# Weight division moved off GpSimd, a second shared input, stores behind loads, and unread matmuls, in a three-layer decoder on one core

## The chip, the core and the metric
The kernel runs on one core of a Trainium2 chip. The core has TensorE (PE; its weight loads are listed as PEld), VectorE (DVE), ScalarE (ACT), GpSimd (POOL) and SyncE (SP), each with its own in-order queue. An engine waits on semaphores that others raise. TensorE writes to eight PSUM banks (`bank[0]` to `bank[7]`). The metric is the device time of one launch in microseconds, the median of several runs.

## The reference
Three residual layers over x of 16 batches x 256 positions x 256 features, each on a layer norm:
```python
x = x + attention(_layernorm(x))                 # rfft filter of q and k, softmax over time, wo, norm
x = x + xattn(_layernorm(x), ctx, ctx)           # recurrence over 256 positions:
#   r = decay*r + k*v;  inp = (q*r) @ Wi.T + bi;  gate = sigmoid(inp @ Wg.T + bg)
#   state = tanh((gate*state + (1-gate)*inp) @ A.T + inp @ Bm.T);  out = state @ Wo.T + bo
x = x + ffn(_layernorm(x))
#   scores = softmax(x @ gate_w.T); top 2 of 8 experts, weights normalised,
#   an expert keeps its first 1280 tokens
#   y = sum over kept experts of weight * (silu(x @ we_gate.T) * (x @ we_up.T)) @ we_down.T
#   sh = (silu(x @ ws_gate.T) * (x @ ws_up.T)) @ ws_down.T      (512 hidden features)
#   return y + sh
```

## The kernel before
**Attention** takes the first 268 us and is not touched.

**Recurrence** (`recurrence`, L700 to L1133). The 256 positions are cut into NS = 16 spans of T = 16 steps; 16 batches stand beside each other. A step's chain goes round three engines: TensorE multiplies the blended state by A, cut into f16 parts (L1089: 12 matmuls on the high part, 4 on the low), ScalarE takes tanh (L980), VectorE forms gate*state and its parts (L878 to L881), and TensorE has the next step. In between, each engine has pieces of other spans in its queue, in an order written out by hand in `turn(n, q)`. On TensorE, span n's turn carries the projection of span n-1 (L1008, steps 0 to 3), the router's scores of n-2 (L1079, steps 4 to 7), the input sums of n+2 (L1032, steps 4 to 7), gate sums of n+2 (L1054, steps 10 to 12), sums of span n+1 (L1019, L1025, steps 0, 2, 8 to 15) and transposes. In the last two spans (14 and 15) the pieces for n+1 and n+2 fall away; behind them, turns 16 and 17 hold only what is left of spans 14 and 15: the projection, VectorE's residual and norm, transposes (L1071), ScalarE's copy (L939) and scores. `keep_warm(n)` (L1092) issues n matmuls whose result nobody reads; it is called in the lead-in turns, ahead of the first step, only. A matmul with plain f32 operands, as those, is two records in the trace.

**Feed-forward** (`ffn`). A block of its own, entered by all engines together at 603.3 us. The operands of its matmuls are split into two fp32r parts, high (a copy) and low (operand minus high), and three products are taken (`three_products`). It has two stages.

*Routing and shared experts* (`route_and_share`, `shared_experts`). For each of 16 pieces i of 256 tokens: `x_high` (ScalarE, L1229) and `x_low` (VectorE, L1234) split the input, `gate_up` for h = 0, 1 (TensorE, 24 matmuls each, L1207), tanh (ScalarE, L1242), `gated` (VectorE, two operations, L1253 and L1255), `hidden_high` and `hidden_low` (L1248, L1260), `down` (24 matmuls, L1222) and `add` into `resid` (VectorE, L1265). There is one x_hi and one x_lo, so `x_high(i+1)` waits until both `gate_up(i)` are done. `gate_up(i, h)` also waits for `gated` of two halves before (its banks). On VectorE the first three pieces are woven into the routing (L1457 to L1500), a chain in which each operation waits for the one before: softmax, two maxima, `picked`, a scan, counts and slots. After `slots_of(0)` GpSimd begins 64 indirect DMAs that copy token rows to `dispatched` (L1427). Before that it divides the weights of the first two experts (`divide`: three casts, L1325, and three subtractions, L1329). SyncE's queue: small tables and expert weights, then the stores of the pieces in pairs, eight DMAs a pair (`store(i)`, L1387, waits for `add` of both), then the routed experts' loads.

*Routed experts* (`routed_experts`). Eight experts of 1280 slots are 40 groups g of 256; ten groups, two experts, are a turn, with j the group in it. For each group: load of the rows and of their weights and destinations (SyncE, L1549 and L1552), 4 transposes (L1606), `x_high` (ScalarE, L1669) and `x_low` (VectorE, L1711), `gate_up` (24 matmuls, L1622), tanh (L1692), two gated operations (L1722, L1724), `hid_hi` (L1696) and `hid_lo` (L1726), `down` of the group before (12 matmuls, L1637), `weigh` (ScalarE, two halves, L1679) into one of five outputs, and `send` (GpSimd, two indirect DMAs that add to `out`, L1578). `send` waits for both halves; at each fifth group it also waits until all former sends have landed. After the fifth group GpSimd divides the weights of an expert two further on. SyncE's third load of rows stands behind the stores of the last pair of pieces.

## Time and profile before
| | |
|---|---|
| runs, median (lowest to highest) | 972.02 us (971.41 to 972.28), 3 runs |
| profiled execution | 976.35 us, of it 974.5 us from the first to the last instruction (span) |
| mean granted TensorE clock | 0.956 |
| busy in the span | PE 883.9 us, DVE 628.4, ACT 415.0, POOL 374.4 |
| recurrence's steps end, feed-forward begins | 591, 603 us |
| shared experts without a gap on PE | 634 to 752 us |
| routed experts without a gap on PE | 773 to 950 us |
| last matmul, last send begins, end | 956, 967, 974.5 us |

Times in the rows are us from the span's start. A timeline's row gives the start, the duration, the engine, the line and the operation, how many of it were merged, and in brackets how long the engine stood idle before it and whom it waited for. A matmul's duration includes its way through the array, so starts tell how long it holds TensorE. PEclk is the granted clock, 1.00 being 2.4 GHz.

### The profile page before, as it was taken

To read this page: it belongs to the slowest core of one execution; us is meant where nothing else is said; L and a number is where in the kernel's file an instruction comes from. 1 tells how busy PE (TensorE), PEld (TensorE's weight loads), DVE (VectorE), ACT (ScalarE), POOL (GpSimd) and SP (SyncE) were. 2 spreads that over 40 slices of the span, in tenths; PEclk is the share of its full clock that TensorE was granted. 3 is DMA by queue.
4 is the path that set the end of the run, shared out by engine and by line. 5 is a ranking of instruction groups with operands and counts; after the bars stand their busy time and mean duration, and the time that the engine had idled before them with its cause. 6 is when DMAs were issued, how large, how long until landed. Compare 5 with 4: busy or idle time off the path is not lost. (4 is left out here: it accounts for less than half of the span.)

```text
span 974.5 us, 25077 instructions
## 1 busy us (share of the span) xinstructions
PE 883.9 (91%) x9114; PEld 787.6 (81%) x9129; DVE 628.4 (64%) x1868; ACT 415.0 (43%) x993; POOL 374.4 (38%) x388
## 2 busy tenths in 40 slices
PE   1769999999889999999999986799999799999991
PEld 1557777777677888888888875799999799999991
DVE  5537887887745767777777654975666365556650
ACT  1345666656343344344443422233333255555541
POOL 4114334443430010010010000577740178888876
PEclk9998999999998999999999965899999899999996
DMA  4389300000020001001000002034323467677544
GB/s 149 97 269 411 136 14 19 22 22 22 33 66 2 24 24 46 24 22 43 22 22 24 13 13 68 28 120 146 126 88 60 105 132 135 126 136 137 98 66 48
DMA packets 77964, 76.84 MB, mean 79 GB/s; under 512 B 20538, under 2 KB 74062, under 8 KB 76622
## 3 DMA queue, kind: packets, MB, share of 16 engines
q1 hardware_dynamic: 62692, 58.14, 20.1%
q0 software_dynamic: 14592, 17.33, 9.7%
q8 instruction: 40, 0.66, 0.3%
q10 hardware_dynamic: 618, 0.54, 0.2%
q14 instruction: 22, 0.18, 0.1%
HBM read 34.94 MB, written 38.93 MB: 76 GB/s over the span
## 5 line engine op out<-in xcount | busy, mean ns | idle before, releaser
L1578 POOL DMA_INDIRECT out<-tok,slot_beside x80 | 126.5, 1581 | 85.5 <-ACT tok L1679 65.3
L1089 PEld LDWEIGHTS bank<-blend_hi,a_part 128*128 128x128 f16 x3072 | 103.6, 97 | 43.1 <-DVE blend_hi L878 32.8
L1089 PE MATMUL bank<-blend_hi,a_part 128*128 128x16 f16 x3072 | 117.1, 170 | 7.4 <-DVE blend_hi L878 7.2
L980 ACT ACTIVATE state<-bank 128x32 f32<-128x32 f32 x256 | 50.5, 197 | 170.9 <-PE bank L1089 168.4
L878 DVE TENSOR_TENSOR blend_hi<-gate,state 128x32 f16<-128x32 f32 x256 | 49.3, 193 | 77.3 <-ACT state L980 75.6
L795 POOL TENSOR_SCALAR ve_in<-mv_in 128x2 f32<-128x2 f32 x16 | 3.5, 217 | 225.4 <-DVE mv_in L837 225.4
L1427 POOL DMA_INDIRECT dispatched<-tok,slot_rank x64 | 66.3, 1036 | 29.7 <-issue 19.2
L1089 PE MATMUL bank<-blend_lo,a_part 128*128 128x16 f16 x1024 | 64.0, 171 | 0.0
L337 POOL TENSOR_TENSOR ctx_sq<-tok 128x512 f32 (+1 forms) x16 | 16.6, 1039 | 103.8 <-DVE sums_all L526 78.9
L881 DVE TENSOR_TENSOR blend_lo<-blend,blend_hi 128x32 f16<-128x32 f32 x256 | 49.1, 192 | 8.9
L602 PE MATMUL bank<-fwd,xn 128*128 128x256 f32 x128 | 34.1, 414 | 21.0 <-DVE xn L455 21.0
L1696 ACT ACTIVATE shared_hid_hi<-tok 128x512 fp32r<-128x512 f32 x40 | 25.3, 632 | 59.1 <-DVE tok L1724 59.1
L1726 DVE TENSOR_TENSOR shared_hid_lo<-tok,shared_hid_hi 128x512 fp32r<-128x512 f32 x40 | 31.9, 798 | 28.0 <-ACT shared_hid_hi L1696 28.0
L1722 DVE SCALAR_TENSOR_TENSOR tok<-tok,bank 128x512 f32<-128x512 f32 x40 | 27.5, 688 | 33.2 <-ACT tok L1692 33.2
L1248 ACT ACTIVATE shared_hid_hi<-shared_h 128x512 fp32r<-128x512 f32 x32 | 20.2, 632 | 65.1 <-DVE shared_h L1255 65.1
L879 DVE TENSOR_TENSOR blend<-gate,state 128x32 f32<-128x32 f32 x256 | 47.5, 185 | 0.0
L602 PEld LDWEIGHTS bank<-fwd,xn 128*128 128x128 f32 x128 | 25.2, 208 | 26.4 <-DVE xn L455 12.0
L1008 PE MATMUL bank<-wxo_t,state 128*128 128x256 f32 x128 | 45.1, 439 | 0.0
L1032 PE MATMUL bank<-ret,wi_t 128*128 128x256 f32 x128 | 43.5, 430 | 1.5 <-DVE ret L824 1.5
L1089 PEld LDWEIGHTS bank<-blend_lo,a_part 128*128 128x128 f16 x1024 | 43.8, 97 | 0.0
L1025 PE MATMUL bank<-rest,a_half 128*128 128x256 f32 x128 | 43.0, 419 | 0.0
L1692 ACT ACTIVATE tok<-bank 128x512 f32<-128x512 f32 x40 | 23.9, 598 | 38.9 <-PE bank L1622 38.9
(301 smaller groups left out, 2822.7 us busy)
## 6 DMA issues: line engine op xcount, KB each, us to landing
dispatched<-zeros SPq DMA_DIRECT2D x10, 1088.0 KB, 15.4
tok<-dispatched SPq DMA_DIRECT2D x40, 256.0 KB, 2.9
resid<-in_x SPq DMA_DIRECT2D x16, 256.0 KB, 2.7
tok<-in_ctx_t SPq DMA_DIRECT2D x2, 2048.0 KB, 12.0
x_after_attention<-resid SPq DMA_DIRECT2D x16, 256.0 KB, 2.1
resid<-x_after_attention SPq DMA_DIRECT2D x16, 256.0 KB, 2.7
tok<-xf SPq DMA_DIRECT2D x16, 256.0 KB, 2.5
out<-resid SPq DMA_DIRECT2D x64, 64.0 KB
```

The source lines that it names most:

```text
L602: last = nc.tensor.matmul(bank[0][:, m * S:(m + 1) * S], xn[:, k, m * P:(m + 1) * P], fwd[:, k, :], start=(k == 0), stop=(k == SB - 1))
L878: nc.vector.tensor_tensor(blend_hi[:, :, :], gate[q][:, :, t, :], before, ALU.mult).then_inc(hi_ready, 1)
L879: nc.vector.tensor_tensor(blend[:, :, :], gate[q][:, :, t, :], before, ALU.mult).then_inc(blended, 1)
L881: nc.vector.tensor_tensor(blend_lo[:, :, :], blend[:, :, :], blend_hi[:, :, :], ALU.subtract).then_inc(lo_ready, 1)
L980: nc.scalar.activation(state[q][:, :, t, :], acc[q][:, :, t, :], ACT.Tanh, scale=1.0 / (A_UP * UP)).then_inc(tanh_done, 1)
L1008: nc.tensor.matmul(out, state[q][:, k, s * (T // SB):(s + 1) * (T // SB), :], w["wxo_t"][:, k, :], start=(k == 0), stop=False)
L1025: nc.tensor.matmul(acc[q][:, n].rearrange("p t b -> p (t b)"), a_half[:, k, n * P:(n + 1) * P], rest[q][:, k, :], start=False, stop=False, ...
L1032: last = nc.tensor.matmul(in_i[:, n * W:(n + 1) * W], w["wi_t"][:, k, n * P:(n + 1) * P], ret[:, k, :], start=(n == 0 and k == 0), stop=Fa ...
L1089: last = nc.tensor.matmul(acc[q][:, m, t, :], a_part[i][:, k, m * P:(m + 1) * P], operand[:, k, :], start=False, stop=False, skip_group_ch ...
L1427: nc.gpsimd.indirect_dma_start(out=dispatched, out_offset=bass.IndirectOffsetOnAxis(slot[k][:, n:n + 1], 0), in_=rows_all[:, n, :], in_off ...
L1578: nc.gpsimd.indirect_dma_start(out=rows_out, out_offset=bass.IndirectOffsetOnAxis(beside[:, j, k, 1:2].bitcast(U32), 0), in_=yo[j % ECH][: ...
L1726: nc.vector.tensor_tensor(flat(hid_lo[q][:, :, :]), tile, flat(hid_hi[q][:, :, :]), ALU.subtract).then_inc(hid_lo_ready, 1)
```

## The change
1. In the recurrence `keep_warm` also runs behind a step's matmuls: 2 calls at steps 4 to 7 and 10 of span 14, 2 at steps 4 to 15 of span 15, 12 in turn 16 before the last transposes, 2 in turn 17 before the last scores. In front of the shared experts TensorE gets 6 unread calls on the identity.
2. The shared experts get two x_hi and x_lo; each turn begins with the split of the next input, which waits for the `gate_up` of two inputs before. In the routing, the cast of the destinations, the wait for the tables and ScalarE's copy of the masks stand further back.
3. GpSimd divides only the first two experts, behind the 64 dispatches. For the others, ScalarE (`high`) and VectorE (`low`) each take one of the three matrices in groups j = 1, 2, 3 (the turn's second expert) and 6, 7, 8 (the next turn's first).
4. SyncE: the first two loads of rows stand before the stores of pieces 12 and 13, the third behind these, and the fifth behind those of 14 and 15.
5. `send` waits for each half by itself; the very last `down` writes its second half to `bank[0]`, so ScalarE can take the first one earlier.

Parts of the diff:
```diff
+                warm_down = {(NS - 2, t): 2 for t in (4, 5, 6, 7, 10)}
+                warm_down.update({(NS - 1, t): 2 for t in range(4, T)})
+                warm_down.update({(NS, 8): 12, (NS + 1, 0): 2})
...
-                            keep_warm(warm_up.get((n, t), 0))
+                            keep_warm(warm_up.get((n, t), 0), out_y)
                         if here(n):
                             step(n, q, t)
+                        if isinstance(n, int):
+                            keep_warm(warm_down.get((n, t), 0), in_i)
...
-                for i in range(0, B - 2, 2):
+                for i in range(0, B - 4, 2):
...
-    x_hi = sb("shared_x_hi", [P, KB, S], F32R)
-    x_lo = sb("shared_x_lo", [P, KB, S], F32R)
+    x_hi = [sb(f"x_hi{q}", [P, KB, S], F32R) for q in range(2)]
+    x_lo = [sb(f"x_lo{q}", [P, KB, S], F32R) for q in range(2)]
...
-    def x_high(act, i, first):
+    def x_high(act, i, q, first):
         if not first:
-            act.wait_ge(up_done, i * 2)
+            act.wait_ge(up_done, i * 2 - 2)
             act.sem_inc(waited, 1)
-        nc.scalar.activation(x_hi[:, :, :], xt_all[:, :, i, :], ACT.Copy).then_inc(x_hi_ready, 1)
-
-    def x_low(dve, i):
+        nc.scalar.activation(x_hi[q][:, :, :], xt_all[:, :, i, :], ACT.Copy).then_inc(x_hi_ready, 1)
+
+    def x_low(dve, i, q):
         dve.wait_ge(x_hi_ready, i + 1)
         dve.sem_inc(waited_dve, 1)
-        nc.vector.tensor_tensor(x_lo[:, :, :], xt_all[:, :, i, :], x_hi[:, :, :], ALU.subtract).then_inc(x_lo_ready, 1)
+        nc.vector.tensor_tensor(x_lo[q][:, :, :], xt_all[:, :, i, :], x_hi[q][:, :, :], ALU.subtract).then_inc(x_lo_ready, 1)
...
     def act_turn(act, i, q, first=False, early=False, last=False):
+        if not last:
+            x_high(act, i + 1, 1 - q, first)
         tanh(act, i, 0, first)
         hidden_high(act, i, q, 0, early)
-        if not last:
-            x_high(act, i + 1, False)
         tanh(act, i, 1, first)
         hidden_high(act, i, q, 1, early)
 
     def dve_turn(dve, i, q, last=False):
 
+        if not last:
+            x_low(dve, i + 1, 1 - q)
         gated(dve, i, 0)
         hidden_low(dve, i, q, 0)
-        if not last:
-            x_low(dve, i + 1)
         gated(dve, i, 1)
...
+    def high(act, turn, q, name):
+
+        act.wait_ge(loaded[q], turn * 48 + 48)
+        act.sem_inc(waited, 1)
+        nc.scalar.activation(held[q][0][name][:, :, :], raw[q][name], ACT.Copy).then_inc(hi_ready, 1)
+
+    def low(dve, turn, q, n, name):
+        dve.wait_ge(hi_ready, turn * 6 + (q * 3 + n + 1))
+        dve.sem_inc(waited, 1)
+        nc.vector.tensor_tensor(held[q][1][name][:, :, :], raw[q][name], held[q][0][name][:, :, :], ALU.subtract).then_inc(lo_ready, 1)
...
+        shared.act_turn(act, 0, 0, first=True, early=True)
         act.wait_ge(loaded, 48)
         nc.scalar.activation(masks[:, :, :], masks_f[:, :, :], ACT.Copy).then_inc(masks_ready, 1)
-        shared.act_turn(act, 0, 0, first=True, early=True)
...
+        for _ in range(6):
+            nc.tensor.matmul(bank[1][:, 0:P], ident[:, :], ident[:, :], start=True, stop=True)
...
-        for q in range(2):
-            experts.divide(pool, 0, q)
...
+        for q in range(2):
+            experts.divide(pool, 0, q)
...
-                if isinstance(turn, int) and turn == 0 and j == 2:
-                    routing.store(sp, B - 2)
+                if isinstance(turn, int) and turn == 0 and j in (2, 4):
+                    routing.store(sp, B - 6 + j)
...
-            pool.wait_ge(y_ready, turn * (PAIR * 2) + (j * 2 + 2))
             if j % ECH == 0:
                 if isinstance(turn, int) and turn == 0 and j == 0:
                     pool.wait_ge(routing.stored, 16 * (B // 2) * TT)
                 else:
                     for b in range(ECH):
                         pool.wait_ge(sent[b], turn * 64 + j // ECH * 32)
-            pool.sem_inc(waited, 1)
             for k in range(2):
+                pool.wait_ge(y_ready, turn * (PAIR * 2) + (j * 2 + k + 1))
+                pool.sem_inc(waited, 1)
                 nc.gpsimd.indirect_dma_start(out=rows_out, out_offset=bass.IndirectOffsetOnAxis(beside[:, j, k, 1:2].bitcast(U32), 0),
...
-                if more and j % ECH == ECH - 1:
-                    pool.wait_ge(down_done, turn * PAIR + (j + 1))
-                    pool.sem_inc(waited, 1)
-                    experts.divide(pool, turn + 1, j // ECH)
...
+                sums = bank[0] if end and s == 1 else bank[6 + q]
                 products = [(lhs[:, m, s * P:(s + 1) * P], rhs[:, m, :]) for lhs, rhs in three_products((hid_hi[q], hid_lo[q]), (hi["down"], lo["down"])) for m in range(KB)]
                 for n, (lhs, rhs) in enumerate(products):
-                    last = nc.tensor.matmul(bank[6 + q][:, s * E:(s + 1) * E], lhs, rhs, start=(n == 0), stop=(n == len(products) - 1))
+                    last = nc.tensor.matmul(sums[:, s * E:(s + 1) * E], lhs, rhs, start=(n == 0), stop=(n == len(products) - 1))
+                if end and s == 0:
+                    last.then_inc(half_done, 1)
...
+                if j in (1, 2, 3) and not start:
+                    experts.high(act, turn, 1, MATRICES[j - 1])
+                if j in (6, 7, 8) and more:
+                    experts.high(act, turn + 1, 0, MATRICES[j - 6])
...
+                if j in (1, 2, 3) and not (isinstance(turn, int) and turn == 0):
+                    experts.low(dve, turn, 1, j - 1, MATRICES[j - 1])
+                if j in (6, 7, 8) and more:
+                    experts.low(dve, turn + 1, 0, j - 6, MATRICES[j - 6])
```

TensorE's queue in span 14, one step before and behind the first scores. Before:
```order
L1089 MATMUL bank<-blend_hi,a_part 128x16 [waits blend_hi_ready]
L1089 MATMUL bank<-blend_hi,a_part 128x16 x11
L1089 MATMUL bank<-blend_lo,a_part 128x16 [waits blend_lo_ready]
L1089 MATMUL bank<-blend_lo,a_part 128x16 x3
L1079 MATMUL bank<-gate_t,xt 128x8 [waits lg_ready,xt_ready]
L1089 MATMUL bank<-blend_hi,a_part 128x16 [waits blend_hi_ready]
```

and now:
```order
L1090 MATMUL bank<-blend_hi,a_part 128x16 [waits blend_hi_ready]
L1090 MATMUL bank<-blend_hi,a_part 128x16 x11
L1090 MATMUL bank<-blend_lo,a_part 128x16 [waits blend_lo_ready]
L1090 MATMUL bank<-blend_lo,a_part 128x16 x3
L1096 MATMUL bank<-wxo_t 128x256 x2
L1080 MATMUL bank<-gate_t,xt 128x8 [waits lg_ready,xt_ready]
L1090 MATMUL bank<-blend_hi,a_part 128x16 [waits blend_hi_ready]
```

L1096 is the line of `keep_warm`; its two calls stand between the step and the score, and so does every such pair of steps 4 to 7 (later ones stand straight ahead of the next step or of its transposes).

SyncE's queue where the shared experts end (L1387 and L1404 are the stores; `tok<-dispatched` and `slot_beside<-dispatched` are a group's load). Before:
```order
L1387 DMA out<-resid 16x4x256 [waits sh_added]
L1387 DMA out<-resid 16x4x256 x7
L1549 DMA tok<-dispatched 128x2x256 [waits sent]
L1552 DMA slot_beside<-dispatched 128x2x2
L1549 DMA tok<-dispatched 128x2x256
L1552 DMA slot_beside<-dispatched 128x2x2
L1387 DMA out<-resid 16x4x256 [waits sh_added]
L1387 DMA out<-resid 16x4x256 x7
L1549 DMA tok<-dispatched 128x2x256 [waits et_done]
L1552 DMA slot_beside<-dispatched 128x2x2
L1549 DMA tok<-dispatched 128x2x256 [waits et_done]
L1552 DMA slot_beside<-dispatched 128x2x2
```

and now:
```order
L1404 DMA out<-resid 16x4x256 [waits sh_added]
L1404 DMA out<-resid 16x4x256 x7
L1568 DMA tok<-dispatched 128x2x256 [waits sent]
L1571 DMA slot_beside<-dispatched 128x2x2
L1568 DMA tok<-dispatched 128x2x256
L1571 DMA slot_beside<-dispatched 128x2x2
L1404 DMA out<-resid 16x4x256 [waits sh_added]
L1404 DMA out<-resid 16x4x256 x7
L1568 DMA tok<-dispatched 128x2x256 [waits et_done]
L1571 DMA slot_beside<-dispatched 128x2x2
L1568 DMA tok<-dispatched 128x2x256 [waits et_done]
L1571 DMA slot_beside<-dispatched 128x2x2
```

The stores ahead of the first load were those of pieces 12 and 13 and are those of 10 and 11; those ahead of the third load were of 14 and 15 and are of 12 and 13.

VectorE's queue from the start of the feed-forward (`wi_t`, `a_t`, `bm_t` are buffers of the routing; `tok<-dest` is the cast of the destinations). Before:
```order
L1457 TENSOR_REDUCE top<-logits 128x32
L1458 TENSOR_TENSOR a_t<-logits,top 128x256 [waits route_steps]
L1234 TENSOR_TENSOR shared_x_lo<-sums_all,shared_x_hi 128x512 [waits route_steps,sh_x_hi_ready]
L1461 CAST tok<-dest 128x32x8 [waits route_loaded]
L1463 TENSOR_REDUCE total<-wi_t 128x32 [waits exp_done,route_steps]
L1464 RECIPROCAL top<-total 128x32 [waits route_steps]
L1465 TENSOR_TENSOR wi_t<-wi_t,top 128x256 [waits route_steps]
L1466 TENSOR_REDUCE best<-wi_t 128x32 [waits route_steps]
L1446 TENSOR_TENSOR a_t<-wi_t,best 128x256 [waits route_steps]
L1447 TENSOR_TENSOR a_t<-a_t,per_expert 128x256 [waits route_steps]
L1448 TENSOR_REDUCE top<-a_t 128x32 [waits route_steps]
L1449 TENSOR_TENSOR bm_t<-a_t,top 128x256 [waits route_steps]
```

and now:
```order
L1476 TENSOR_REDUCE top<-logits 128x32
L1477 TENSOR_TENSOR a_t<-logits,top 128x256 [waits route_steps]
L1240 TENSOR_TENSOR x_lo<-sums_all,x_hi 128x512 [waits route_steps,sh_x_hi_ready]
L1480 TENSOR_REDUCE total<-wi_t 128x32 [waits exp_done]
L1481 RECIPROCAL top<-total 128x32 [waits route_steps]
L1482 TENSOR_TENSOR wi_t<-wi_t,top 128x256 [waits route_steps]
L1240 TENSOR_TENSOR x_lo<-sums_all,x_hi 128x512 [waits route_steps,sh_x_hi_ready]
L1485 TENSOR_REDUCE best<-wi_t 128x32 [waits route_loaded]
L1465 TENSOR_TENSOR a_t<-wi_t,best 128x256 [waits route_steps]
L1466 TENSOR_TENSOR a_t<-a_t,per_expert 128x256 [waits route_steps]
L1467 TENSOR_REDUCE top<-a_t 128x32 [waits route_steps]
L1468 TENSOR_TENSOR bm_t<-a_t,top 128x256 [waits route_steps]
```

The cast and its wait for `route_loaded` have left the third place; the low part of the second input stands in the row of the softmax.

## Rows read from the trace of the kernel before
**Rows 1.** Windows: start:end, length, busy us of PE, PEld, DVE, ACT, POOL, PEclk, DMA, GB/s.
```profile
561.20:574.90 13.70, 12.93 (x170) 10.59 (x170) 7.31 (x38) 2.49 (x11) 0.92 (x2) 0.50 0.07 22
...
581.70:595.30 13.60, 10.41 (x160) 8.12 (x158) 6.90 (x34) 3.38 (x12) 0.97 (x2) 0.50 0.07 22
...
634.20:752.50 118.30, 118.30 (x984) 118.16 (x984) 74.90 (x114) 41.49 (x70) 65.78 (x64) 1.00 0.36 109
...
772.70:950.00 177.30, 177.30 (x1503) 177.12 (x1502) 107.26 (x150) 91.81 (x188) 147.01 (x107) 1.00 0.64 116
```

**Rows 2.** Timeline of PE, steps of spans 13 and 14: start, us, matmuls, idle before.
```profile
544.59 0.45 PE L1089 MATMUL bank<-blend_hi,a_part 128*128 128x16 f16 x12
...
545.75 0.45 PE L1089 MATMUL bank<-blend_hi,a_part 128*128 128x16 f16 x12
...
559.48 0.46 PE L1089 MATMUL bank<-blend_hi,a_part 128*128 128x16 f16 x12 [0.29 <-DVE blend_hi L878]
...
559.92 0.37 PE L1079 MATMUL bank<-gate_t,xt 128*128 128x8 f32 x2
...
560.58 0.46 PE L1089 MATMUL bank<-blend_hi,a_part 128*128 128x16 f16 x12 [0.29 <-DVE blend_hi L878]
...
563.56 0.51 PE L1089 MATMUL bank<-blend_hi,a_part 128*128 128x16 f16 x12
...
565.45 0.51 PE L1089 MATMUL bank<-blend_hi,a_part 128*128 128x16 f16 x12
```

**Rows 3.** Timeline of PE, unread calls of `keep_warm` before the recurrence.
```profile
267.75 7.14 PE L1095 MATMUL bank<-wxo_t 128*128 128x256 f32 x32 [1.18 <-PEq L266]
```

**Rows 4.** Timelines of PE and of DVE, end of the recurrence.
```profile
591.43 2.05 PE L1008 MATMUL bank<-wxo_t,state 128*128 128x256 f32 x4
...
599.12 1.11 PE L1071 MATMUL bank<-ident,xf 128*128 128x128 f32 x4 [2.79 <-DVE xf L867]
...
595.58 0.76 DVE L847 TENSOR_TENSOR resid<-bank,resid 128x256 f32<-128x256 f32 x2 [4.80 <-PE bank L1010]
```

**Rows 5.** PE's waits from 603 us, timelines of DVE and PE in the routing.
```profile
PE bank L1207 <- DVE shared_x_lo L1234: 7.6, 3, 3.8
...
606.64 0.30 DVE L1461 CAST tok<-dest 128x256 uint32<-128x256 f32 x1 [1.56 <-DMA masks_f<-in_before]
...
614.80 1.75 DVE L1234 TENSOR_TENSOR shared_x_lo<-sums_all,shared_x_hi 128x512 fp32r<-128x512 f32 x1
...
630.67 0.42 DVE L1492 TENSOR_TENSOR a_t<-a_t,wg_t 128x256 f32<-128x256 f32 x1
...
634.19 0.50 PE L1207 MATMUL bank<-shared_x_hi,ws_gate_t_hi 128*128 128x256 f32 x2 [1.08 <-DVE shared_h L1255]
```

**Rows 6.** PE's waits, SP's timeline, chain of waits (start, us, what), at the passage.
```profile
PE bank L1606 <- DMA slot_beside<-dispatched: 6.5, 2, 5.7
...
758.56 4.66 SPq L1387 DMA_DIRECT2D out<-resid  x8
...
763.74 2.58 DMA slot_beside<-dispatched
...
771.23 1.44 PE bank L1637 x12
```

**Rows 7.** POOL and ACT timelines at the end; line L1578 (duration ns min/median/max).
```profile
966.81 1.56 POOL L1578 DMA_INDIRECT out<-tok,slot_beside  x1 [0.30 <-issue]
...
953.02 0.82 ACT L1679 ACTIVATE tok<-bank,slot_beside 128x256 f32<-128x256 f32 x2
...
L1578 POOL DMA_INDIRECT out<-tok,slot_beside x80: 1539/1567/2053, 775.6 to 966.8; - x80
```

**Rows 8.** Timelines of DVE and PE, two groups of the routed experts.
```profile
907.39 0.69 DVE L1711 TENSOR_TENSOR slots_x_lo<-bank,slots_x_hi 128x512 fp32r<-128x512 f32 x1 [0.52 <-ACT slots_x_hi L1669]
...
909.76 0.48 PE L1622 MATMUL bank<-slots_x_hi,expert_gate_hi 128*128 128x256 f32 x2
...
914.47 0.48 PE L1622 MATMUL bank<-shared_x_hi,expert_gate_hi 128*128 128x256 f32 x2
```

More of the change, by code:

```diff
@@ L1471, in vector @@
         shared.hidden_low(dve, 0, 0, 0)
-        shared.x_low(dve, 1)
         first_of_best(1, place)
@@ L1481, in vector @@
         shared.hidden_low(dve, 0, 0, 1)
+        shared.x_low(dve, 2, 0)
+        shared.gated(dve, 1, 0)
+        chain(v.tensor_copy(row_dest, over_experts(dest0[:, :])))
         chain(v.tensor_tensor(total[:, :], best[0][:, :], best[1][:, :], ALU.add))
```

63 lines of the change are left out of this document (32 added, 31 removed).

## The prediction
> **What bounds the kernel now.** I read the page first, then the windows with the granted clock, then the waits and the chain of waits, then the timelines of single engines. The page shows TensorE busy nearly throughout, so most stages are bound by it, and a change pays only where it stands idle or at the lower clock. In the shared experts after 634 us and in the routed experts from 772.7 to 950 us it is busy without a gap at the full clock [rows 1]: work moved between other engines gives nothing there as long as it stays hidden. What is left lies in four places: the last two spans of the recurrence, of which 13.7 and 13.6 us are granted 0.5, that is 1.2 GHz [rows 1]; the routing, where VectorE makes TensorE wait [rows 5]; the passage from shared to routed experts, where TensorE waits for a transfer [rows 6]; and the tail, where GpSimd still sends for a dozen us after TensorE's last matmul [rows 7].
>
> **Recurrence, 48 unread calls (10 in span 14, 24 in span 15, 14 behind it): +2.3 us.** One call of `keep_warm` is two matmul records. 32 of them took 7.14 us at full clock [rows 3], 0.22 each, so 0.44 a call and 0.87 a pair. At half clock a pair would be 1.75. A light step (score only) starts at 559.48, TensorE is free at 559.92, and the next begins at 560.58 [rows 2]: 0.44 of work and 0.66 of waiting for ScalarE and VectorE, period 1.10. A pair does not fit into 0.66. With the pair and the score (0.22) the step takes 0.44+0.87+0.22 = 1.53, without the score 1.35 with a change of operand.
> - Span 14: four steps with a score, 4 x 0.45 = +1.8 us. Its steps 8 to 15 then run at full clock. A step with two input sums and a rest sum takes 1.89 at half clock (563.56 to 565.45) and 1.16 at full clock (544.59 to 545.75) [rows 2]. By such starts the eight take 9.25 us with the pair in step 10, against 11.96 now, and the first of span 15 gives 0.25: -2.95. Span 14 ends 1.1 us earlier in all.
> - Span 15: 4 x 0.45, then six steps of 1.35 against 1.12, one of 1.55 against 1.12, and the last pair (0.87 and the transposes) stands right in front of the projection: +1.8+1.4+0.45+0.65 = +4.3. So the projection starts at 594.5 instead of 591.43 [rows 4].
> - The projection at full clock takes 2.1 us instead of the 4.1 from 591.43 to where VectorE can begin: VectorE is 1.1 late in all.
> - Behind it are the scores of span 14 (0.9), then 12 calls, 5.2 us. They hold TensorE until 602.6. The transposes they stand before could start 3.5 us after the projection's end, as now (599.12 [rows 4]), so at 600.1. The 12 calls delay them by 2.5 us. Transposes and scores at full clock give 1.3 back; the last two calls lie beside ScalarE's copy. The recurrence ends 1.1+2.5-1.3 = 2.3 us later.
> Bounds: -1.5 (the 12 calls fit the wait and only the clock shows) and +7 (the clock drops once more in span 14's steps 11 to 13, which get no call, and the pairs behind run at 1.75).
>
> **Routing: -7.4 us.** Now VectorE waits until 606.64 for the masks, in front of a cast nobody needs yet [rows 5]. `x_low(1)` waits for TensorE to leave the single input, and then runs 1.75 us, beside GpSimd's division, where one of this size takes 0.69 elsewhere [rows 5, 8]. TensorE waits 7.6 us in all for that low part [rows 5]. With two inputs, the cast moved back and GpSimd silent, I lay VectorE's new order end to end from the same start of the block (603.3). An operation of 256 elements costs 0.42 and a gap, 0.45 [rows 5]; one of 512 costs 0.65 pipelined, a gated pair 1.35. First low part done 605.1; three steps, second low part, five steps: 609.3; gated 610.7; two steps, low, four steps, gated: 615.4; `picked`, scan and two: 617.7; low, third low part, gated: 620.3; cast, four steps, low: 622.4; seven steps: 625.4; gated: 626.8. TensorE's fifth `gate_up`, from which on it has no gap, waits for that one; it starts at 634.19 now [rows 5]. TensorE itself reaches it at 624.4, having waited 1.6 us before the fourth. 634.2-626.8 = 7.4. The six unread identity calls run while TensorE waits for the first low part, so they cost nothing; if the clock is low there, the first `gate_up` takes some 2 us more and 1.5 reach VectorE. Bounds -5 (the low clock lasts through the first three `gate_up` and some operations stretch beside DMAs) and -9 (`picked` and the scan, which I took at 0.45 and 1.0 undisturbed, and all gaps are at their shortest).
>
> **Passage: -8.0 us.** SyncE issues eight stores of the last pair in 4.66 us from 758.56, and only then the third load, whose second part lands at 763.74+2.58 = 766.3 [rows 6]. TensorE waits 6.5 us in two pieces, 5.7 the longer [rows 6]. After the change the first two loads stand ahead of the stores of pair 12, so they are there long before 752.5; the third goes out once the first transposes are done (753.1) and lands at 756. TensorE then does the last shared `down` from 753.95 (VectorE's add before it), `gate_up(0)` to 759.7, transposes and `gate_up(1)` to 763.1, `down(0)` from 763.2; it starts at 771.23 now [rows 6]. What is late next is the load behind the last stores: issued 762.4, landed 765.9, needed at 769.4. Bounds -5.7 and -8.5.
>
> **Routed experts: 0.** ScalarE gets one copy (0.6) and VectorE one subtraction (0.69) in six of ten groups of 4.71 us (909.76 to 914.47 [rows 8]), both in front of the next input's parts. VectorE's `x_low` starts at 907.39 and ends at 908.08, TensorE takes it at 909.76 [rows 8]: 1.68 of slack. The copy delays `x_high` by 0.55 and the subtraction another 0.65: 1.2 late, covered. Without cover the excess would be paid 18 times. Bounds 0 and +5.
> Of the port that VectorE and GpSimd might fight for, the rows show both sides: a subtraction of two SBUF tensors took 1.75 us beside GpSimd's division [rows 5], while the 80 sends, all among such subtractions, have a median of 1567 ns and a longest of 2053 [rows 7]. By the Trainium skill (SBUF — State Buffer, section "Who interferes with whom") a VectorE instruction with two SBUF inputs contends with a GpSimd instruction that reads SBUF, and the second to issue blocks wholly; that speaks against giving VectorE 18 more such subtractions. By it each could hold one send up for its 0.7 us, 12.6 us of GpSimd's time over the stage, and the sum would still not move, since GpSimd then has room; by the rows it is 0.5 us now and then.
>
> **Tail: -7.7 us.** A send costs 1.56+0.30 [rows 7], ten a group of five are 18.6 of 23.6 us. Each division cost GpSimd some 7 us more, and that made the queue late: its last send starts at 966.81, though ScalarE wrote the last but one pair at 953.02 [rows 7]. Without divisions the send of that pair starts at 953.4 and four follow each other: 953.4, 955.3, 957.1, 959.0. The last starts 7.8 us earlier; 0.1 I leave to the wait for all landings in front of each fifth group. The last half sent early gives nothing, since GpSimd is the later one there. Bounds -5 and -9.
>
> **Sum.** +2.3-7.4-8.0+0-7.7 = -20.8. The profiled execution took 976.35 (span 974.5, 1.85 around it): 955.5. The median of the runs is 4.33 below the profiled one, so 951.2.
>
> **Rivals.**
> 1. The unread matmuls cost much more: the clock drops all the same between them, and each pair costs 1.75. Eight steps +1.3 and seven +1.05 make 18, of which perhaps a third is hit: +6 over my sum, 957. For it: steps 11 and 12 stay light. Against: a pair leaves hardly a gap in TensorE's stream.
> 2. They cost nothing, as the calls overlap the waits and the first `gate_up` profits more: 947.5. For it: 2.8 us without any matmul ahead of 599.12 [rows 4]. Against: 0.87 does not fit into 0.66.
> 3. The tail does not shrink: the waits for landings in front of each fifth group, or the sends themselves, keep GpSimd behind. TensorE comes 13 us earlier and the end follows by less: 7.7 lost, 959. Against: 18.6 of 23.6 us.
> 4. The other side, slower: the divisions reach TensorE. Place: ScalarE waits for the weights' load at the head of its queue, with `x_high` behind it, and VectorE behind ScalarE. Price: 18 times what exceeds 1.68 us. The gains are used up when each matrix makes `x_low` 1.68+1.16 = 2.8 late instead of 1.2; at 3 us it is 975. For it: both engines take their queue in order. Against: each load is issued two groups (9 us) ahead.
> 5. The change does not do what it says, in that GpSimd's division of the first two experts, now behind the 64 dispatches, comes late for the first routed group. The 64 dispatches take 65.8+63 x 0.30 = 84.7 us [rows 1, 7], from 626 to 711, the division some 13 more: 724, needed at 757.
>
> **How the numbers follow.** Forecast 0.60, rival 1 0.16, rival 2 0.14, rival 3 0.06, rival 4 and 5 together 0.04. The forecast's own range, from the terms' bounds taken half way, is 947 to 956; with rivals 1 and 2 it becomes 944 to 958.5. 0.2% (1.9 us) is about what a measurement of this kernel can tell from no change. All but rival 4 are faster by far more: faster 0.95, same 0.02, slower 0.03.
>
> **What would show it.** In the changed profile: granted 1.0 through the last two spans, light steps with a start every 1.5 us; the recurrence's end 2 to 3 us later; TensorE without a gap from 23.5 us after the routing's start; no wait of over 1 us for `slot_beside`; TensorE full in the routed experts with a group in 4.7 us; GpSimd idle between sends, its last send about 2 us after ScalarE's last scaling. Wrong it would be by half clock in the last spans, by TensorE waiting for `x_lo` in the routed experts, or by a row of sends without a gap to the end.

## The result

The changed kernel is faster: median 957.94 us of 4 runs (955.74 to 961.50), against 972.15 of 4 runs of the kernel before (971.41 to 976.56). The ratio is 0.984, with a 95% interval of 0.981 to 0.987. The prediction was 951.2 us with a range of 944.0 to 958.5: the direction was right and the time lies 0.6 us inside the upper end. The kernel is 6.7 us slower than the forecast. By medians the gain is 14.2 us; between the two profiled executions (976.35 and 957.73) it is 18.6, against 20.8 by the sum.

The windows of the changed kernel's profile, in the columns of [rows 1], show the clock first:

```profile
556.00:580.00 24.00, 23.59 (x382) 19.91 (x381) 13.75 (x73) 6.53 (x25) 1.50 (x2) 1.00 0.04 14
580.00:604.00 24.00, 23.46 (x249) 20.45 (x248) 9.63 (x45) 4.64 (x15) 2.04 (x5) 1.00 0.07 23
...
628.00:632.00 4.00, 4.00 (x23) 4.00 (x24) 3.86 (x8) 1.57 (x3) 3.16 (x3) 0.65 0.19 70
...
772.00:940.00 168.00, 168.00 (x1418) 167.81 (x1416) 107.71 (x160) 95.40 (x194) 111.92 (x71) 1.00 0.66 120
```

The last two spans of the recurrence, where stretches of 13.7 and 13.6 us were granted 0.5 [rows 1], now run at 1.0, the 2.4 GHz level. The routed experts keep TensorE busy for all of 168 us. But there is a stretch at 0.65 around 630 us, which no step of the prediction had.

TensorE's timeline shows where that one begins, and what the unread calls (L1096, four records are one pair) make of a light step:

```profile
556.45 1.11 PE L1096 MATMUL bank<-wxo_t 128*128 128x256 f32 x4
557.39 0.28 PE L1080 MATMUL bank<-gate_t,xt 128*128 128x8 f32 x2
557.53 0.45 PE L1090 MATMUL bank<-blend_hi,a_part 128*128 128x16 f16 x12
...
559.02 0.45 PE L1090 MATMUL bank<-blend_hi,a_part 128*128 128x16 f16 x12
...
625.13 0.40 PE L1213 MATMUL bank<-x_hi,ws_up_t_lo 128*128 128x256 f32 x2
627.96 0.51 PE L1213 MATMUL bank<-x_hi,ws_gate_t_hi 128*128 128x256 f32 x2 [2.42 <-DVE shared_h L1261]
...
629.32 0.63 PE L1213 MATMUL bank<-x_hi,ws_gate_t_lo 128*128 128x256 f32 x2
```

A light step starts every 1.49 us, against 1.10 in [rows 2]. The `gate_up` that the prediction calls the fifth (counting the halves it is the sixth, that of the third input's second half; below it keeps the name of the prediction) starts at 627.96, where it started at 634.19 [rows 5]. TensorE stood idle in front of it, and 1.4 us after it starts a pair of its matmuls takes 0.63 instead of 0.40: the granted clock has fallen. That costs 1.5 us (experiment 5) which the forecast did not hold.

Of TensorE's waits (in all, times, longest) from 600 us to the end these are the rows:

```profile
PE bank L1213 <- DVE shared_h L1261: 3.9, 2, 2.4
PE bank L1650 <- DVE shared_hid_lo L1749: 2.3, 2, 2.1
PE bank L1422 <- PEq L766: 0.5, 1, 0.5
PE bank L1228 <- DVE resid L1271: 0.5, 1, 0.5
PE bank L1213 <- DVE x_lo L1240: 0.2, 1, 0.2
```

The 7.6 us for the shared input's low part [rows 5] have shrunk to 0.2, and the 6.5 us for `slot_beside` [rows 6] are gone. The wait for VectorE's product `shared_h` has grown: before, it was the 1.08 us in front of 634.19 [rows 5]. SyncE's timeline shows why the transfer is no longer late: each load goes out ahead of the stores that stood before it.

```profile
728.19 0.43 SPq L1568 DMA_DIRECT2D tok<-dispatched  x1
...
740.36 3.62 SPq L1404 DMA_DIRECT2D out<-resid  x8
748.24 0.40 SPq L1568 DMA_DIRECT2D tok<-dispatched  x1
...
752.98 4.35 SPq L1404 DMA_DIRECT2D out<-resid  x8
```

ScalarE's scalings (L1698) of the last pair but one, in its timeline, and then GpSimd's last sends in its own:

```profile
941.23 0.82 ACT L1698 ACTIVATE tok<-bank,slot_beside 128x256 f32<-128x256 f32 x2
```

```profile
942.57 1.55 POOL L1597 DMA_INDIRECT out<-tok,slot_beside  x1 [0.92 <-ACT tok L1698]
944.42 1.55 POOL L1597 DMA_INDIRECT out<-tok,slot_beside  x1 [0.30 <-issue]
946.27 1.55 POOL L1597 DMA_INDIRECT out<-tok,slot_beside  x1 [0.30 <-issue]
948.13 1.55 POOL L1597 DMA_INDIRECT out<-tok,slot_beside  x1 [0.30 <-DMA out<-tok,slot_beside]
```

The last send starts at 948.13, where it was 966.81 [rows 7], and GpSimd now waits for ScalarE ahead of the fourth from the end. The sends themselves take as long as they did [rows 7], though VectorE now makes 18 more subtractions beside them (duration in ns, min/median/max):

```profile
L1597 POOL DMA_INDIRECT out<-tok,slot_beside x80: 1539/1549/2057, 762.4 to 948.1; - x80
```

### The profile page after: what moved, and what is told of

Its sections match the earlier page's. It is cut to its first block and busy times, and to the rows that moved or that the text cites. A ratio compares the mean times of both kernels' runs of the same rounds, so it can differ in the third digit from the quotient of the medians.

```text
span 955.8 us, 25418 instructions
## 1 busy us (share of the span) xinstructions
PE 890.6 (93%) x9237; PEld 794.4 (83%) x9237; DVE 632.1 (66%) x1886; ACT 424.5 (44%) x1011; POOL 338.3 (35%) x352
## 5 line engine op out<-in xcount | busy, mean ns | idle before, releaser
L1749 DVE TENSOR_TENSOR shared_hid_lo<-tok,shared_hid_hi 128x512 fp32r<-128x512 f32 x40 | 27.7, 694 | 28.0 <-ACT shared_hid_hi L1715 28.0
L1009 PE MATMUL bank<-wxo_t,state 128*128 128x256 f32 x128 | 42.8, 419 | 0.0
L1745 DVE SCALAR_TENSOR_TENSOR tok<-tok,bank 128x512 f32<-128x512 f32 x40 | 27.5, 687 | 18.6 <-ACT tok L1711 18.6
L629 PE MATMUL bank<-wqk_hi,fxt_hi 128*128 128x512 f32 x64 | 25.5, 479 | 15.3 <-DVE bias_parts L493 15.3
```

## The experiments

Since executions differ by some us long before any edit takes effect, I read each profile by the distances between five points: A, the start of span 14's step 4, the first with an unread pair (556.00 in the changed kernel); B, VectorE's first reduction of the routing (603.85); C, the fifth `gate_up` (627.96); D, the first routed `down` (758.62); E, the end of the span (955.8). Every entry is a difference of two starts in a timeline, in us. The medians are those of each run's executions; the kernel before, run beside them on four chips, had medians of 974.62 (the runs 1 to 4), 976.45 (5 to 8), 974.44 (9 to 11) and 976.07 (12).

| run | A at | A to B | B to C | C to D | D to E | A to E | median |
|---|---|---|---|---|---|---|---|
| before | 557.27 | 46.07 | 30.85 | 136.87 | 203.4 | 417.2 | 972.15 |
| 1 before again | 558.12 | 44.51 | 31.41 | 137.85 | 203.1 | 416.9 | 974.86 |
| changed | 556.00 | 47.85 | 24.11 | 130.66 | 197.2 | 399.8 | 957.94 |
| 5 changed again | 556.83 | 48.85 | 24.04 | 129.19 | 197.2 | 399.3 | 958.58 |
| 2 no calls | 556.32 | 44.50 | 25.48 | 130.61 | 197.2 | 397.8 | 956.04 |
| 3 GpSimd divides | 557.01 | 48.75 | 24.29 | 129.18 | 204.3 | 406.5 | 964.71 |
| 4 stores first | 554.25 | 47.82 | 24.04 | 135.79 | 197.6 | 405.3 | 965.98 |
| 6 one input | 554.80 | 47.81 | 24.65 | 129.36 | 197.2 | 399.0 | 957.66 |
| 7 division first | 556.54 | 47.81 | 29.65 | 129.17 | 197.2 | 403.9 | 963.57 |
| 8 calls only | 555.33 | 47.84 | 31.24 | 135.78 | 204.3 | 419.2 | 978.19 |

From A on, the change is worth 17.1 to 17.9 us (two profiles of each kernel). A itself lies anywhere from 553.16 to 559.29 in the 14 profiles of this case, in no relation to the edits that I can see.

**1. The kernel before, once more.**

> The kernel before once more, unchanged, for the spread of its executions. Theory A (the 4.33 us that I carried over from the profiled execution to the median belong to one slow draw of the kernel before, not to every kernel): the profiled execution of this run lies within 1.5 us of the median, at 971 to 973, and the half clock of its early recurrence lasts another time than the 6.83 us of the first. Rival B (a profiled execution is always some 4 us above the median, and the changed kernel's 957.73 was the lucky one): 976 again.

The median of 12 executions was 974.86, from 972.21 to 976.82, and the profiled one was the 976.82. Theory A's number, a profiled execution within 1.5 us of the median, missed, and rival B's 976 came. But rival B's rule, a profiled execution always above the median, does not hold: the changed kernel's profiled executions took 957.73 and, in run 5, 958.01, next to medians of 957.94 and 958.58; that of run 4 lies 4.6 below its median, that of run 12 5.0 above. What the run showed instead is that the 972.02 from which I took the 4.33 us was the odd number: every later comparison gave the kernel before 974.4 to 976.5.

**2. The changed kernel without the unread calls.**

```
-                warm_down = {(NS - 2, t): 2 for t in (4, 5, 6, 7, 10)}
-                warm_down.update({(NS - 1, t): 2 for t in range(4, T)})
-                warm_down.update({(NS, 8): 12, (NS + 1, 0): 2})
+                warm_down = {}
```

> The changed kernel without the 48 unread calls of the recurrence; the six identity calls stay. Theory A (my steps, as the two traces bear them out: the calls cost 1.8 us in the recurrence and give the first gate_up its full clock, worth 1.5 us at most behind it): within 2 us of the changed kernel's 957.9, from 956 to 959. The last two spans are granted 0.5 again and the block behind the recurrence starts some 2 us earlier than with the calls. Rival B (the missing part of the forecast gain was eaten by these calls): 952 or less.

956.04 us (954.43 to 959.92; ratio to the kernel before 0.981, interval 0.979 to 0.984). Its windows:

```profile
556.00:580.00 24.00, 21.25 (x363) 17.15 (x362) 14.01 (x74) 6.85 (x26) 0.93 (x2) 0.83 0.04 13
580.00:604.00 24.00, 16.80 (x192) 14.20 (x189) 12.16 (x51) 6.04 (x17) 2.35 (x6) 0.57 0.13 37
```

The clock is at 0.57 again, and the block behind the recurrence still starts 3.3 us earlier (A to B 44.50 against 47.85). Some 1.4 us come back in the routing, for one thing as the six identity calls now run at half clock (the first `gate_up` starts 2.55 us after B instead of 1.80). Without them the kernel is 1.5 to 2.0 us shorter from A to E. So by the profiles the calls cost some 2 us, and did not eat 6: theory A, though the block starts 3.3 us earlier and not 2. The medians do not confirm the 2 us: with the calls the ratio is 0.982 (run 5), without them 0.981, each against the kernel before beside it.

**3. GpSimd divides again.** `experts.high` and `experts.low` leave ScalarE and VectorE, and the routed part of GpSimd has its old lines:

```
+                if more and j % ECH == ECH - 1:
+                    pool.wait_ge(down_done, turn * PAIR + (j + 1))
+                    experts.divide(pool, turn + 1, j // ECH)
```

> The changed kernel with the routed experts' division back on GpSimd (ScalarE's and VectorE's copies and subtractions removed; the first two experts still behind the 64 dispatches). Theory A (GpSimd's queue sets the tail; the routed groups themselves are hidden either way): TensorE's end stays within 1 us, the last send starts 6 to 8 us later, 964 to 966. Rival B (ScalarE's and VectorE's new work costs the groups something that the tail's gain conceals): TensorE's last group ends over 1 us earlier than in the changed kernel. Rival C (division gave nothing either way): 958.

964.71 us (961.95 to 966.97; ratio 0.990, interval 0.988 to 0.992): 6.1 to 6.8 above the changed kernel. GpSimd's end:

```profile
944.59 1.56 POOL L1597 DMA_INDIRECT out<-tok,slot_beside  x1 [0.30 <-ACT tok L1705]
946.45 1.56 POOL L1597 DMA_INDIRECT out<-tok,slot_beside  x1 [0.30 <-issue]
...
955.78 1.56 POOL L1597 DMA_INDIRECT out<-tok,slot_beside  x1 [0.30 <-issue]
```

A row of sends with only the gap of issue between them, to the end. D to E is 7.1 us longer. TensorE's last matmul starts 184.98 us after D (944.21), in the changed kernel 184.92 (943.54): the groups cost the same whoever divides. Theory A holds (the last send starts 7.65 us later); B and C fall.

**4. Stores first.**

```
-                for i in range(0, B - 4, 2):
+                for i in range(0, B - 2, 2):
...
-                if isinstance(turn, int) and turn == 0 and j in (2, 4):
-                    routing.store(sp, B - 6 + j)
+                if isinstance(turn, int) and turn == 0 and j == 2:
+                    routing.store(sp, B - 2)
```

> The changed kernel with the old order of the sync queue: stores of pair 12 ahead of the first two loads, stores of pair 14 ahead of the third load. Theory A (the passage's whole gain comes from the order of the loads): two waits of TensorE for slot_beside come back, 6 us together, and the time is 964 to 966. Rival B (part of the passage's gain comes from the silent GpSimd or from elsewhere, or the tail takes a later start up, since GpSimd sets the end): 960 to 963.

965.98 us (961.42 to 967.54; ratio 0.991, interval 0.989 to 0.993). The wait is back, as the first row of TensorE's waits from 600 to 770 us says:

```profile
PE bank L1618 <- DMA slot_beside<-dispatched: 4.9, 2, 4.5
```

C to D is 5.1 to 6.6 us longer than in the two profiles of the changed kernel, and nothing is given back behind it (D to E 197.6). By the medians it is 7.4 to 8.0; the profiled execution, 961.42, was the fastest of its six, so the profile shows the smaller loss. The mean granted clock of the six points the same way: 0.973 in the two of 961.4 and 961.6 us, 0.967 to 0.971 in the four of 965.3 to 967.5; where in these four it was lower no profile shows. The order of the queue carries the passage's gain, 5.1 to 6.6 of 6.2 to 7.7 us. Part of the loss is clock: TensorE is granted 0.66 in 760 to 770 us of the kernel before, and 0.73 in 750 to 760 us of this run, around these waits, and 1.0 throughout the passage of the changed kernel.

**5. The changed kernel, once more.**

> The changed kernel once more, unchanged, on one chip with the next three. Theory A (29 executions of the kernel before had a median near 974.7, not 972.15, so the change is worth more than the first comparison said): median 956 to 959, 16 to 18 us below the kernel before. Rival B (the median moves up with that of the kernel before): 960 and 14 us below.

958.58 us (956.91 to 959.48), 17.9 below the kernel before; ratio 0.982, interval 0.980 to 0.983. Theory A. Its profile has no low clock behind the gap of 2.42 us before C, which is there all the same: C to D is 129.19, against 130.66. The same gap of 2.42 us stands in the profiles of runs 2, 3 and 4 too, and the clock fell behind it in run 2 and not in the others: in two of five. So the 1.5 us come in some executions and not in others, in a gap that is always there.

It has another low stretch, one that the first profile of the changed kernel lacks:

```profile
568.00:572.00 4.00, 3.82 (x62) 3.18 (x60) 2.54 (x12) 0.79 (x4) 0.00 (x0) 0.78 0.08 26
572.00:576.00 4.00, 4.00 (x58) 3.01 (x58) 1.46 (x9) 0.94 (x4) 0.00 (x0) 0.79 0.14 46
```

It begins in the steps of span 14 that get no call, and A to B is 1.0 us longer for it, here and in run 3.

**6. One shared input.** `x_high` and `x_low` are back at their old places, on one tile:

```
-            act.wait_ge(up_done, i * 2 - 2)
+            act.wait_ge(up_done, i * 2)
...
-        shared.x_low(dve, 1, 1)
         dve.wait_ge(loaded, 48)
...
         shared.hidden_low(dve, 0, 0, 0)
+        shared.x_low(dve, 1, 1)
```

> The changed kernel with a single shared input again: `x_high` and `x_low` at their old places, waiting for TensorE to leave the one tile. The masks' cast, the order of the rest and the silent GpSimd stay. Theory A (by VectorE's order in the trace, the fifth `gate_up` waits for `gated(1, 1)` at 627.96 with either, and the loop behind has room): TensorE waits 1 to 2 us before the third and before the fourth pair's input, but the fifth starts within 1 us of the changed kernel's; 957 to 960. Rival B (the second input carries the routing's gain, as my prediction named it first): 5 us slower, 962 to 964.

957.66 us (955.86 to 958.79), the same as run 5 beside it (ratios to the kernel before 0.981, 0.979 to 0.983, and 0.982). TensorE's waits from 600 to 640 us:

```profile
PE bank L1213 <- DVE x_lo L1240: 3.1, 3, 1.8
PE bank L1213 <- DVE shared_h L1261: 1.1, 1, 1.1
```

TensorE waits for the low part again, 1.8 and 1.1 us, and then only 1.1 instead of 2.4 for the product in front of C. B to C is 0.6 us longer. The second input gives the routing next to nothing: what it saves is waited for at the next place. Theory A; rival B falls.

**7. The division in front of the dispatches.** `experts.divide(pool, 0, q)` for both `q` stands ahead of the loop with the 64 indirect DMAs, as in the kernel before.

> The changed kernel with GpSimd's division of the first two experts in front of the 64 dispatches again, beside VectorE's routing steps. Theory A (part of the routing's gain is that VectorE's operations with two SBUF inputs are no longer stretched, 1.75 against 0.69 us): the fifth `gate_up` starts 2 to 5 us later, 960 to 963. Rival B (only `x_low` is touched, once): under 1 us, 958.

963.57 us (962.28 to 967.0; ratio 0.988, interval 0.986 to 0.990), 5.0 above run 5. B to C is 5.5 us longer and all else as it was; VectorE works from B to C with no pause over 0.2 us in either kernel, so what lengthens its operations moves C. VectorE's timeline in that run, and then one row of GpSimd's:

```profile
614.43 1.43 DVE L1466 TENSOR_TENSOR a_t<-a_t,per_expert 128x256 f32<-128x256 f32 x1
615.90 0.42 DVE L1467 TENSOR_REDUCE top<-a_t 128x32 f32<-128x256 f32 x1
...
618.02 0.69 DVE L1261 SCALAR_TENSOR_TENSOR shared_h<-shared_h,bank 128x512 f32<-128x512 f32 x1
...
622.59 1.25 DVE L1497 CAST total_bf<-wxo_t 128x256 bf16<-128x256 f32 x1
```

```profile
615.54 1.44 POOL L1335 TENSOR_TENSOR expert_up_lo<-ws_up_t,expert_up_hi 128x512 fp32r<-128x512 f32 x1
```

In the changed kernel the first of these took 0.42 and the cast 0.29. The reduction and the operation with one input from a bank are untouched beside the same division. The Trainium skill (SBUF — State Buffer, section "Who interferes with whom") has it so: a VectorE operation with two SBUF inputs shares a port with a GpSimd operation that reads SBUF, a reduction never does, and casts may. The trace agrees in all four rows of VectorE. Theory A, a little over its 2 to 5 us in B to C and over its 963 in time.

**8. The calls alone, in the kernel before.** The table `warm_down` of experiment 2 and its use, nothing else.

> The kernel before with nothing but the 48 unread calls of the recurrence. Theory A (they cost 2 us net in the changed kernel, as its variant without them showed; here the second `gate_up` waits for VectorE anyhow): 0.5 to 2.5 us slower than the kernel before, 975 to 977, with both spans granted 1.0. Rival B (in the kernel before they pay, as its first `gate_up` runs at half clock): 1 us or more faster, 973.5 or less.

978.19 us, 12 runs (975.51 to 982.74), against 976.45 beside it: ratio 1.002, interval 1.001 to 1.004. By themselves the calls make the kernel 1.7 us slower. A to B is 47.84 and the clock 1.0 in both windows; the late start is not won back behind it. The difference is theory A's, though by its interval it may be anything from 1 to 4 us; the time lies over its 977, as the kernel before stood at 976.45 here.

**9 and 10. A version that does better: the gap before C.** VectorE's product `gated(1, 1)` moves ahead of the steps that give the slots; run 10 leaves out the unread calls as well.

```
         shared.hidden_low(dve, 1, 1, 0)
+        shared.gated(dve, 1, 1)
         dve.wait_ge(counted, 1)
...
         slots_of(0)
-        shared.gated(dve, 1, 1)
```

> The changed kernel with VectorE's `gated(1, 1)` moved ahead of the seven steps that give the first rank's slots (3.0 us), so that TensorE finds its bank free. Theory A (TensorE waits 2.42 us before the fifth `gate_up` for that operation alone, in five profiles alike, and nothing behind it is later than needed): that wait goes, and all behind comes 2 to 2.5 us earlier, with the low clock behind it gone where it came: 955 to 956.5. Rival B (the dispatches start 1.4 us later and the delay comes out in the passage or the tail): 957 to 959.

> Both edits at once: `gated(1, 1)` early and no unread calls in the recurrence. Theory A (the gains of 2.0 to 2.5 each stand in different places and add up): 953 to 954.5. Rival B (they share one limit, VectorE's chain through the routing): 955.5 or more.

955.53 us (953.22 to 957.68) and 955.98 us (955.36 to 956.98). The first looks like theory A's number, but the profile does not bear it out. TensorE's waits from 600 to 650 us in run 9:

```profile
PE bank L1228 <- DVE resid L1271: 2.0, 1, 2.0
PE bank L1213 <- DVE shared_h L1261: 1.7, 2, 1.5
```

The 2.42 us before the fifth `gate_up` are gone and 1.97 stand before `down(1)`, for VectorE's `add(0)`, which is queued behind all slot steps. B to D is 153.21 us, against 153.23 in run 5 and 154.77 in the changed kernel with the clock's fall. In run 10 it is 155.71, against 156.09 in run 2 without the move. So the edit gives 0 to 0.5 us. The rest of run 9's lower median is not of its making as far as can be seen: the kernel before stood 2.0 us lower on this chip too, and the ratio, 0.981, is that of run 5 within its interval. For run 9 both theories missed: rival B looked for the loss in the dispatches, it lies in `add(0)`. For run 10 rival B's number came, and the medians of runs 10 and 2 are the same. Runs 9 and 10 ran on one chip and differ in the unread calls alone: with them 955.53, without 955.98. By the medians the pairs cost nothing here, where the profiles from A to E give them 0.8 us (398.2 against 397.4), the one without having the clock's fall.

**11. One unread call instead of two.**

```
-                warm_down = {(NS - 2, t): 2 for t in (4, 5, 6, 7, 10)}
-                warm_down.update({(NS - 1, t): 2 for t in range(4, T)})
-                warm_down.update({(NS, 8): 12, (NS + 1, 0): 2})
+                warm_down = {(NS - 2, t): 1 for t in (4, 5, 6, 7, 10)}
+                warm_down.update({(NS - 1, t): 1 for t in range(4, T)})
+                warm_down.update({(NS, 8): 7, (NS + 1, 0): 2})
```

> `gated(1, 1)` early, one unread call (0.44 us) instead of two in each step of the last two spans, and 7 instead of 12 behind the projection. Theory A (one call fits the 0.66 us of waiting in a light step, so it costs nothing, and if the clock stays at 1.0 the heavy steps, the projection and the last scores run faster): light steps keep a period of 1.1, the recurrence's last part takes 3 to 5 us less than without calls, 950 to 952. Rival B (with single calls the granted clock falls to 0.5 all the same, and a call of 0.87 no longer fits): light steps of 1.3 to 1.5 us, 955 to 957.

948.95 us (946.94 to 949.60; ratio 0.974, interval 0.972 to 0.976), 6.6 below run 9 on the same chip. Rows of TensorE's timeline, and then the windows:

```profile
557.25 0.46 PE L1090 MATMUL bank<-blend_hi,a_part 128*128 128x16 f16 x12
...
557.69 0.68 PE L1096 MATMUL bank<-wxo_t 128*128 128x256 f32 x2
558.20 0.28 PE L1080 MATMUL bank<-gate_t,xt 128*128 128x8 f32 x2
558.35 0.46 PE L1090 MATMUL bank<-blend_hi,a_part 128*128 128x16 f16 x12
```

```profile
556.00:580.00 24.00, 23.64 (x405) 19.90 (x404) 15.13 (x78) 6.95 (x27) 1.50 (x2) 0.93 0.04 14
580.00:596.00 16.00, 16.00 (x178) 12.42 (x177) 7.99 (x37) 4.19 (x13) 1.88 (x4) 1.00 0.08 28
```

A light step with one call starts every 1.10 us (557.25, 558.35), the period that it had without any [rows 2], and the clock stays at 1.0 but for one short stretch, at 568 to 572 us, again in steps of span 14 without a call. A to B is 41.02 us: 6.8 less than with pairs, 3.5 less than without calls. The share of each edit follows from the rows: eight light steps less 0.39 each are 3.1 us, the steps without a score 1.35 less 1.10, seven times, 1.8, and five calls less behind the projection 2.2 (3.27 us for them instead of 5.43): 7.1 in all, for the 6.8 of A to B. Against run 10, the same kernel without calls on the same chip, one call is worth 7.0 us by the medians and 6.4 from A to E (391.0 against 397.4): 3.5 of these in the recurrence and 3.0 from B to D, where run 10 has its first `gate_up` and the stretch behind `add(0)` at the lower clock. Theory A; the time is a little below its 950 to 952.

**12. The sums early too.** Run 11 with `hidden_low(1, 1, 1)` and `add(0)` ahead of `slots_of(0)`.

> The last kernel (one call, `gated(1, 1)` early) with VectorE's `hidden_low(1, 1, 1)` and `add(0)` also moved ahead of the slots of both ranks (2.2 us). Theory A (TensorE's new wait of 1.97 us before `down(1)` is for that add; once it is gone, TensorE reaches the seventh `gate_up` 0.8 us before VectorE, whose work up to there is unchanged, has its gated product): 1.0 to 1.3 us faster, 947 to 948.5, with one wait of about 0.8 us left. Rival B (VectorE's whole chain from the block's start to the loop is the limit, so any order gives the same): 948.5 to 949.5, the wait of 2 us only moved.

947.35 us, 5 runs (946.82 to 952.36), ratio 0.971, interval 0.969 to 0.973. B to D is 152.14 us against 152.73 in run 11: 0.6 won, where I had said 1.0 to 1.3. TensorE's first row of waits from 596 to 650 us:

```profile
PE bank L1213 <- DVE shared_h L1261: 2.7, 2, 1.4
```

The wait of 2 us has gone to the next `gate_up`, where 1.32 of it remain, for a product that VectorE gives after the slots. The interval overlaps that of run 11, so by time alone the two cannot be told apart. VectorE's work from B to the shared loop is what seems to limit here, more than any one place in its order: most of rival B. No run shortens that work to test it.

## Why the prediction was right, and where it was wrong

The sign and the four places were right, and each of their sizes within 2 us. That the time lies inside the stated range is luck: the range of the forecast itself ended at 956, and it was widened to 958.5 for rival 1, which did not occur; the 1.9 us above 956 came from a step that no rival named, the first below. Step by step, with run 5 as the second profile of the changed kernel:

- **The profiled execution against the median: this step failed, and it is the largest part of the miss.** I took 4.33 us off the sum because the median of the three runs shown lay that far below the profiled execution. The kernel before later had medians of 974.4 to 976.5, so 976.35 was an ordinary, slowish execution and 972.02 a low group. The changed kernel's profiled execution stood at its median. The sum without that step gives 955.5, 2.2 below the profiled 957.73; the gain by the later medians is 17.9 (run 5), for the 20.8 of the sum.
- **Recurrence, +2.3: too low.** The periods came out as worked out: 1.49 for a light step with a pair (1.53), 1.35 for one without a score (1.35). A to B grew by 1.8 against the first profile, but that had an execution with 46.07 where three others without calls had 44.5. Against these it is 3.3, and 4.3 where a stretch at half clock fell in (runs 3 and 5; my bound of +7 named about the place, steps 11 to 13 of span 14, and it costs 1.0). Of the 1.0 that 2.3 falls short of 3.3, half lies in front of the projection, which starts 3.7 us later from A (36.94 against 33.3) where I had 3.1, and half behind it: I took the old projection at half clock to its end, as in rows 4, but in the three other profiles its second half ran faster, 1.24 to 1.28 us instead of 1.91, so 0.3 came back where I had 0.8. Rival 1 (the pair costs 1.75) did not occur. Of rival 2 the profiles show nothing, the calls costing 1.5 to 2.0 us over the whole kernel (run 2), though its first half, that they cost nothing, is what the medians of runs 9 and 10 say.
- **Routing, -7.4: B to C fell by 6.7, and by 7.4 between the second profiles (31.41 and 24.04).** The chain on VectorE was laid out in the right order; `picked` took 1.33 us where I took 0.45, and the scan 0.69 where I took 1.0. What was missing stands behind it: the gap of 2.4 us that I worked out as TensorE's wait before C (624.4 to 626.8) lets the clock fall in some executions, and I put that at nothing; it costs 1.5 us. I had named the second input first as the cause. Run 6 shows that it gives 0.6, and run 7 that GpSimd's silence gives 5.5. The 1 us or so that is left may be the moved cast and its wait of 1.56 us [rows 5], or the first `gate_up` at full clock; no run separates them.
- **Passage, -8.0: held.** C to D fell by 6.2 and 7.7 us against the first profile of before, or by 7.6 from the `gate_up` after the next `down` on, behind the low clock (640.14 to 771.06 before, 635.29 to 758.62 now; the 771.23 of rows 6 is the chain's time for the same `down`, which starts at 771.06). Run 4 gives it by itself: 5.1 to 6.6 in the profile, 7.4 to 8.0 by medians. No load is late next.
- **Routed experts, 0: held.** TensorE has no wait between 772 and 940 us; rival 4, the divisions reaching it through ScalarE's queue, did not occur, and rival 5 not either: GpSimd's division of the first two experts ends at 726.8. Nor did the 18 subtractions hold the sends up: their median is 1549 ns, where it was 1567.
- **Tail, -7.7: 6.2.** The mechanism held (run 3: 7.1 us come back with the divisions), and rival 3 did not occur. The term was oversized in one figure: I let the send of the last pair but one start 0.4 us after ScalarE began its scaling; it starts 1.34 after (941.23 and 942.57). The other half us is ScalarE's: it begins that scaling 182.6 us after D, where it was 182.0 (771.06 to 953.02).

So of the 6.7 us missed, 4.3 are the offset, 0.2 the changed kernel's own distance between profile and median, and 2.2 lie in the terms. By the five points of the first two profiles these 2.2 are: C to D 1.8 (1.5 of it the fallen clock), tail 1.5, B to C 0.7, less 0.5 in the recurrence and 1.3 by which this execution reached A earlier; the rest is rounding.

What stays open: why the three executions of the kernel before that the prediction had were some 2 to 4 us faster than most later ones, why `picked` takes 1.33 us with GpSimd silent (it alone of these operations writes bf16 through a rearranged view, which no run changed), and where the clock was lower in the slower four of run 4's executions.

## What to carry to other kernels

Unread matmuls that hold the clock must fit the wait they fill: against no calls, from A to B, one call of 0.44 us in a wait of 0.66 won 3.5 us, while two calls, which do not fit, lost 3.3. Undo the parts of a change one at a time before crediting one of them, as the part that reads best (the second input) can be worth nothing while a mere reordering on another engine (GpSimd's division) carries the gain. And a shift between a profiled execution and a median of three belongs to the range, not to the forecast.

## What the runs showed of the hardware

- The granted clock stayed at 1.0 in 580 to 596 us of run 11, and in 576 to 600 of run 12, with a single unread call a step, as with two. In span 14's steps without a call it fell in both (0.79 in 568 to 576 us of run 12), and with pairs in two profiles of eight (runs 3 and 5).
- The same wait of 2.42 us on TensorE was followed by the lower clock in two of five profiles (the changed kernel's first, at 0.65 in 628 to 632 us, and run 2) and not in the other three. Behind one of 1.97 us it fell in run 10 (0.68 in 632 to 636 us) and not in run 9.
- GpSimd's division next to VectorE's routing stretches both: VectorE's 0.42 to 1.43 us, and GpSimd's cast of 128x512 from 0.61 to 1.21 us.
- Executions of one kernel on one chip differ by 4.6 us in run 1 (972.21 to 976.82) and by 7.2 in run 8 (975.51 to 982.74).
